# A Mamba block with a feed-forward branch: a reordered prologue before the first step of the recurrence

## The diff under test

The slots are set anew. Of the jobs with negative slots, these move behind step 0's start: five of eight UP tiles, one of two GT tiles, the first UT tile of chunk 1, its normalization and transposes, and the second softplus. In the prologue the three first input weights and the taps are loaded ahead of the other constants, the residual's load (acc) comes later, the first UT matmul waits for each part of xnT alone, and the layernorm's statistics go tile by tile. TensorE transposes the identity 56 times first. For chunk 0, VectorE takes over the small RMS work from GpSimd but the power, and for the first softplus the Relu from ScalarE and the addition from GpSimd. VectorE does u of a tile between the first tap and the others, and the slots of u in chunk 0 come one half-step later (-55 for -56). Positive slots change most up to about 140, the later ones by a few half-steps.

```diff
 SLOT = {
...
-    "UP": (-32, -29, -20, -18, -11, -10, -5, -1, 0, 4, 8, 13, 18, 21, 40, 40, 44, 44, 51, 52, 59, 60, 68, 73, 74, 79, 82, 83,
+    "UP": (-32, -29, -20, 1, 2, 8, 11, 12, 15, 19, 24, 27, 32, 32, 54, 56, 58, 60, 68, 73, 77, 77, 83, 84, 88, 93, 94, 99, 115,
...
-    "UT.u": (-56, -53, -50, -47, -43, -40, -37, -34, 3, 13, 20, 27, 48, 57, 65, 73, 160, 164, 174, 182, 187, 207, 216, 223,
+    "UT.u": (-55, -52, -49, -45, -42, -39, -36, -34, 18, 26, 35, 45, 63, 72, 82, 90, 160, 164, 174, 182, 187, 207, 216, 223,
...
-    "WD": (-66, -62,),
+    "WD": (-66, -64,),
...
-    "soft": (-23, -18, 37, 69, 101, 132, 165, 199, 237, 260, 293, 325, 377, 389, 431, 463,),
+    "soft": (-24, 2, 43, 69, 103, 132, 165, 199, 240, 261, 293, 326, 375, 389, 427, 459,),
...
         def _(sp):
             for t in range(TT):
                 sp.dma_start(xin[:, t], x[0][:, t]).then_inc(s_x0[t], 16)
+            for k in range(WINS):
+                sp.dma_start(win[:, k], w_in[WIN_ORDER[k][1], 0]).then_inc(s_win[k], 16)
+                if k == 0:
+                    sp.dma_start(cw[:], conv_w).then_inc(s_taps, 16)
+                    sp.dma_start(cb[:], conv_b).then_inc(s_taps, 16)
...
                 if h == FIRST - 10:
                     sp.dma_start(wdn16, w_dn).then_inc(s_w16, 16)
+                if h == SLOT["DTT.e"][0]:
                     sp.dma_start(acc[:], x[0]).then_inc(s_acc, 16)
...
-                    act.activation(relu[:, j], ps("Z", i)[:], ACT.Relu, bias=bias).then_inc(s_relu, 1)
+                    if k:
+                        act.activation(relu[:, j], ps("Z", i)[:], ACT.Relu, bias=bias).then_inc(s_relu, 1)
...
+                    if i == 0:
+                        act.activation(warm[:], minus_half[:, 0:1], ACT.Tanh).then_inc(s_warm, 1)
...
+                taps(h, (1,))
                 for i in now(h, "UT.u"):
...
+                taps(h, (2, 3))
...
+                for i in [i for i in now(h, "Z.e") if i < Q]:
+                    dve.wait_ge(s_abs, i + 1)
+                    dve.tensor_scalar(relu[:, i], ps("Z", i)[:], dtb[:, i:i + 1], 0.0, ALU.add, ALU.max).then_inc(s_relu0, 1)
+                if h == SLOT["soft.add"][0]:
+                    dve.wait_ge(s_soft, 2)
+                    dve.wait_ge(s_relu0, Q)
+                    dve.tensor_tensor(delta[:, 0], delta[:, 0], relu[:], ALU.add).then_inc(s_delta, 1)
...
             pe.wait_ge(s_ident, 1)
+            for k in range(BUSY):
+                pe.transpose(pY[0][:, 0:P], ident[:], ident[:])
...
-                            pe.wait_ge(s_xnT, (c + 1) * HT)
+                            if i or kind == "GT":
+                                pe.wait_ge(s_xnT, (c + 1) * HT)
+                        if i == 0 and kind == "UT":
+                            pe.wait_ge(s_xnT, part + 1)
```

More of the change, by code:

```diff
@@ L37 @@
 SLOT = {
[5 rows of a table removed]
-    "DN.a": (39, 39, 100, 100, 196, 196, 256, 256, 342, 342, 399, 399, 456, 456, 496, 496,),
-    "DTT": (-28, 80, 232, 372,),
-    "DTT.e": (-27, 81, 233, 373,),
[6 rows of a table removed]
[L52 to L63, removed]
@@ L64 @@
-    "SSM.r": (-30, 78, 228, 370,),
-    "SSM.w": (-30, 78, 227, 369,),
[5 rows of a table removed]
-    "UP.h": (-29, -26, -12, -12, -8, -7, -2, 2, 5, 7, 12, 17, 21, 24, 43, 43, 47, 50, 54, 58, 63, 66, 72, 76, 77, 82, 85, 86,
[4 rows of a table removed]
-    "UP.t": (-30, -27, -13, -13, -9, -8, -3, 1, 2, 6, 10, 15, 20, 23, 42, 42, 46, 46, 53, 54, 61, 62, 71, 75, 76, 81, 84, 85,
[4 rows of a table removed]
-    "UP.v": (-29, -26, -12, -12, -8, -7, -2, 2, 4, 7, 11, 16, 21, 24, 43, 43, 47, 49, 54, 56, 62, 64, 72, 76, 77, 82, 85, 86,
[16 rows of a table removed]
-    "UT.c": (-59, -56, -53, -50, -46, -43, -40, -37, 0, 5, 14, 23, 45, 51, 60, 66, 157, 159, 167, 176, 182, 204, 211, 216, 290,
-        295, 303, 314, 321, 346, 352, 360,),
@@ L100 @@
-    "UT.t": (-57, -54, -51, -48, -44, -41, -38, -35, 2, 11, 19, 26, 47, 56, 64, 72, 159, 163, 171, 181, 186, 206, 215, 222,
-        292, 302, 310, 317, 324, 348, 356, 364,),
-    "UT.u": (-56, -53, -50, -47, -43, -40, -37, -34, 3, 13, 20, 27, 48, 57, 65, 73, 160, 164, 174, 182, 187, 207, 216, 223,
-        293, 303, 312, 319, 326, 349, 357, 365,),
-    "WD": (-66, -62,),
[5 rows of a table added]
+    "DN.a": (55, 55, 116, 116, 196, 196, 256, 256, 340, 340, 396, 396, 451, 451, 491, 491,),
+    "DTT": (-29, 97, 234, 370,),
@@ new lines @@
+    "DTT.e": (-28, 98, 235, 371,),
[6 rows of a table added]
+    "GT.g": (0, 6, 23, 31, 66, 76, 96, 100, 121, 125, 139, 171, 203, 210, 230, 238, 244, 261, 300, 305, 324, 348, 371, 377,
+        399, 410, 430, 435, 462, 466, 478, 506,),
+    "GT.t": (-1, 5, 22, 30, 65, 75, 95, 99, 120, 124, 138, 170, 202, 209, 229, 237, 242, 260, 299, 304, 320, 347, 370, 376,
+        398, 409, 429, 434, 461, 465, 477, 505,),
+    "HD": (-66, -2, 114, 234,),
+    "LN.r": (-67, -2, 116, 253,),
+    "LN.s": (-70, -70, -69, -68, -32, -29, -26, -23, 96, 99, 104, 106, 226, 229, 236, 240,),
@@ new lines @@
+    "LN.x": (-66, -66, -66, -66, -1, -1, 0, 1, 117, 117, 117, 117, 254, 254, 254, 254,),
+    "SSM": (-38, -37, -36, -36, -35, -34, -33, -32, 90, 90, 90, 90, 90, 90, 90, 91, 224, 224, 224, 224, 224, 224, 224, 225,
+        364, 364, 364, 364, 364, 364, 364, 365,),
+    "SSM.n": (94, 229, 369,),
+    "SSM.q": (-31, 92, 226, 366,),
+    "SSM.r": (-30, 93, 228, 368,),
+    "SSM.w": (-30, 93, 227, 367,),
[5 rows of a table added]
+    "UP.h": (-29, -26, 0, 6, 7, 11, 14, 16, 19, 23, 27, 31, 35, 37, 57, 59, 62, 65, 72, 76, 81, 83, 87, 89, 92, 96, 98, 102,
[4 rows of a table added]
@@ new lines @@
+    "UP.t": (-30, -27, -1, 5, 6, 10, 13, 14, 17, 21, 26, 29, 34, 34, 56, 58, 60, 62, 70, 75, 79, 79, 85, 86, 90, 95, 96, 101,
[4 rows of a table added]
+    "UP.v": (-29, -26, 0, 6, 7, 11, 14, 15, 19, 22, 27, 30, 35, 36, 57, 59, 62, 64, 71, 76, 80, 83, 86, 89, 91, 96, 98, 102,
[16 rows of a table added]
+    "UT.c": (-59, -56, -53, -50, -46, -43, -40, -37, 13, 19, 26, 38, 60, 66, 77, 84, 157, 158, 167, 176, 182, 204, 210, 216,
+        287, 290, 301, 311, 318, 344, 350, 358,),
+    "UT.t": (-57, -54, -51, -48, -44, -41, -38, -35, 17, 25, 34, 44, 62, 71, 80, 89, 159, 163, 171, 181, 186, 206, 215, 222,
+        289, 295, 307, 314, 321, 346, 354, 362,),
@@ L105 @@
+    "UT.u": (-55, -52, -49, -45, -42, -39, -36, -34, 18, 26, 35, 45, 63, 72, 82, 90, 160, 164, 174, 182, 187, 207, 216, 223,
+        290, 297, 309, 316, 323, 347, 355, 363,),
+    "WD": (-66, -64,),
     "WE": (521, 521, 521, 521, 521, 521, 523, 523,),
     "WE.a": (522, 522, 522, 524,),
-    "WO": (139, 139, 139, 140, 141, 142, 143, 144, 147, 147, 147, 148, 149, 150, 151, 152, 267, 267, 267, 268, 269, 270, 271,
-        272, 281, 281, 281, 282, 283, 284, 285, 286, 400, 401, 402, 403, 404, 405, 406, 407, 418, 418, 418, 419, 420, 421, 422,
-        423,),
@@ L110 @@
[L110 to L113, removed]
-    "XH.l": (-39, -38, -37, -36, 89, 90, 91, 93, 247, 249, 251, 254, 383, 384, 387, 389,),
-    "XT": (-65, -65, -65, -63, -8, -7, -6, -6, 114, 114, 116, 118, 265, 273, 275, 275,),
-    "XT.e": (-64, -64, -64, -62, -7, -6, -5, -5, 115, 115, 117, 119, 266, 274, 276, 276,),
-    "YB": (37, 40, 69, 72, 101, 102, 133, 134, 165, 166, 197, 199, 229, 231, 261, 264, 293, 294, 325, 326, 360, 364, 389, 392,
-        426, 428, 457, 460, 485, 488, 517, 518,),
@@ L119 @@
-    "YB.y": (39, 42, 71, 74, 103, 104, 135, 136, 167, 168, 199, 201, 231, 233, 263, 266, 295, 296, 327, 328, 364, 367, 391,
[3 rows of a table removed]
-    "Z.e": (-25, -24, -21, -19, 34, 36, 67, 68, 98, 100, 130, 131, 162, 164, 194, 198, 235, 236, 258, 259, 290, 292, 322, 324,
-        375, 376, 386, 388, 427, 430, 460, 462,),
-    "du1": (-21, -16, 40, 72, 104, 135, 168, 202, 245, 263, 296, 328, 380, 395, 434, 466,),
-    "soft": (-23, -18, 37, 69, 101, 132, 165, 199, 237, 260, 293, 325, 377, 389, 431, 463,),
-    "soft.add": (-22, -17, 38, 70, 102, 133, 166, 200, 241, 261, 294, 326, 378, 391, 432, 464,),
@@ L128 @@
-    "ud": (-48, -47, 6, 7, 38, 39, 70, 71, 102, 103, 134, 135, 166, 168, 198, 200, 230, 231, 262, 263, 295, 296, 327, 327, 358,
+    "WO": (140, 140, 140, 140, 141, 142, 143, 144, 147, 147, 147, 148, 149, 150, 151, 152, 265, 265, 265, 265, 266, 267, 268,
+        269, 278, 278, 278, 278, 279, 280, 281, 282, 397, 398, 399, 400, 400, 401, 402, 403, 415, 415, 415, 415, 416, 417, 418,
+        419,),
+    "WO.a": (146, 146, 154, 154, 271, 271, 284, 284, 405, 405, 421, 421,),
+    "WP": (492, 492, 492, 493, 494, 495, 498, 498, 498, 498, 499, 500,),
@@ new lines @@
+    "WP.a": (497, 497, 502, 502,),
+    "XH": (-60, 100, 241, 380,),
+    "XH.l": (-39, -38, -37, -36, 101, 101, 103, 112, 245, 247, 249, 251, 381, 382, 385, 387,),
+    "XT": (-65, -65, -65, -63, 7, 7, 9, 9, 122, 124, 126, 127, 264, 270, 272, 272,),
+    "XT.e": (-64, -64, -64, -62, 8, 8, 10, 10, 123, 125, 127, 128, 265, 271, 273, 273,),
```

(116 more changed lines are left out.)

## What the kernel has to compute

```python
x = hidden_states                       # 2 x 1024 x 512
xn = layernorm(x)
u, gate = split(xn @ W_in.T)            # 2 x 1024 channels
u = silu(causal_conv4(u) + conv_b)
dt, B, C = rmsnorm each of split(u @ Wx.T, [32, 16, 16])
delta = softplus(dt @ Wdt.T + dt_bias)
state = exp(delta * A) * state + (delta * u) * B    # over time, 16 states a channel
y = sum_n(state * C) + u * D_param
a = (y * silu(gate)) @ W_out.T
f = (silu(xn @ W_gate.T) * (xn @ W_up.T)) @ W_down.T   # 1792 wide, fp16 weights
out = x + a + f
```

## Baseline

| | before |
|---|---|
| time, median of 3 runs | 1257.3 us (1254.83 to 1261.62) |
| profiled execution, its own time | 1260.66 us |
| its span | 1258.9 us |
| PE, PEld busy | 1101.0, 717.6 us (87%, 57%) |
| DVE, POOL, ACT busy | 1026.0, 1019.3, 646.1 us (82%, 81%, 51%) |
| mean granted clock of TensorE | 0.964 |

### Its profile

One profiled execution on the slowest core, in us unless ns is written; L12 is line 12 of the kernel. 1 busy time (PEld: TensorE's weight loads), 2 busy tenths in 40 slices (PEclk: granted clock), 3 DMA queues, 4 the chain that ended last, 5 costly groups with the idle time before them and its releaser, 6 DMA issues.

```text
span 1258.9 us, 18744 instructions
## 1 busy us (share of the span) xinstructions
PE 1101.0 (87%) x5712; PEld 717.6 (57%) x5712; DVE 1026.0 (82%) x1284; ACT 646.1 (51%) x1150; POOL 1019.3 (81%) x627
## 2 busy tenths in 40 slices
PE   4878988889877978997889998789898999999998
PEld 2445645566555546465755655555675565667654
DVE  2626977988698988979996888986987788979985
ACT  3364536565566346464575546463545645545421
POOL 4053978889899978878899988888889987988883
PEclk9978999989998999999999999989998999999999
DMA  7334674646555774655466685647545777675674
GB/s 271 121 120 150 183 220 160 193 149 199 188 193 195 235 254 164 199 198 179 151 206 215 201 285 179 197 144 233 176 159 180 219 233 268 213 245 190 218 240 147
DMA packets 131683, 247.66 MB, mean 197 GB/s; under 512 B 15456, under 2 KB 15584, under 8 KB 130560
## 3 DMA queue, kind: packets, MB, share of 16 engines
q10 hardware_dynamic: 72576, 132.15, 33.5%
q1 hardware_dynamic: 59008, 114.32, 27.0%
HBM read 238.28 MB, written 8.13 MB: 196 GB/s over the span
## 4 chain that ended last, share of the span: by engine, by line
PE 31%; DVE 14%; issue 9%; ACT 6%; ACTq 1%; DMA 1%; POOL 0%; DVEq 0%; SPq 0%
PE pS L904 11%; DVE unit L702 7%; PE pS L916 6%; PE pY L828 6%; PE pS L852 4%; DVE unit L692 3%; ACT pA L536 2%; PE pS L892 2%; PE pS L863 1%; DVE v L769 1%; DVE conv L728 1%; ACT delta L630 1%; ACT L536 1%; DVE hf L778 1%; DVE gs L741 1%
## 5 line engine op out<-in xcount | busy, mean ns | idle before, releaser
L445 POOL TENSOR_TENSOR unit<-unit,crow 128x1024 f32<-128x1024 f32 x256 | 604.2, 2360 | 109.9 <-ACT state L544 63.4
L536 ACT ACTIVATE pA<-delta,amat 128x512 f32<-128x512 f32 x512 | 352.6, 691 | 290.2 <-DVE unit L702 285.3
L702 DVE TENSOR_TENSOR_SCAN unit<-pA,state,unit 128x512 f32<-128x512 f32 x256 | 322.4, 1276 | 48.4 <-ACT pA L536 20.0
L702 DVE TENSOR_TENSOR_SCAN unit<-pA,unit 128x512 f32<-128x512 f32 x256 | 307.5, 1216 | 49.5 <-ACT pA L536 41.6
L436 POOL TENSOR_TENSOR unit<-du,brow 128x512 f32<-128x512 f32 x256 | 326.2, 1274 | 14.2 <-PE pY L828 11.2
L828 PEld LDWEIGHTS pY<-ident,unit 128*128 128x128 f32 x2048 | 248.4, 145 | 131.2 <-issue 106.5
L828 PE MATMUL pY<-ident,unit 128*128 128x128 f32 x2048 | 292.5, 278 | 16.6 <-POOL unit L445 16.6
L852 PE MATMUL pS<-xnT,win 128*128 128x512 f32 x512 | 249.0, 627 | 38.0 <-DVE hf L778 21.9
L892 PE MATMUL pS<-xhi,wgu 128*128 128x256 f16 x896 | 210.0, 280 | 24.9 <-DVE hf L778 11.1
L904 PE MATMUL pS<-wd,hf 128*128 128x512 f32 x448 | 213.3, 605 | 10.7 <-DVE hf L778 8.9
L892 PE MATMUL pS<-xlo,wgu 128*128 128x256 f16 x896 | 209.5, 280 | 0.0
(11 more groups left out here) (83 smaller groups left out, 790.5 us busy)
## 6 DMA issues: line engine op xcount, KB each, us to landing
brow<-b_rows ACTq DMA_DIRECT2D x252, 256.0 KB, 3.7
crow<-c_rows ACTq DMA_DIRECT2D x252, 256.0 KB, 4.2
wgu<-w_gu SPq DMA_DIRECT2D x112, 256.0 KB, 4.1
wd<-wdn_rows SPq DMA_DIRECT2D x112, 256.0 KB, 4.7
wd<-w_out SPq DMA_DIRECT2D x68, 256.0 KB, 4.9
win<-w_in SPq DMA_DIRECT2D x64, 256.0 KB, 5.2
acc<-x SPq DMA_DIRECT2D x4, 1024.0 KB, 7.3
xin<-x SPq DMA_DIRECT2D x3, 1024.0 KB, 5.0
```

The lines of the kernel that those rows point to most:

```text
L445: pool.tensor_tensor(unit[:, s % UNITS], unit[:, s % UNITS], crow[:, s % CROWS].unsqueeze(1).broadcast_to([P, Q, T]), ALU.mult).then_inc(s ...
L536: act.activation(pA[j][:], delta[:, k % 2, j], ACT.Exp, scale=amat[:, Q * p + j, n:n + 1]).then_inc(s_exp[j], 1)
L702: dve.tensor_tensor_scan(unit[:, s % UNITS, j], pA[j][:], unit[:, s % UNITS, j], first, ALU.mult, ALU.add).then_inc(s_scan[j], 1)
```

## Measured

The kernel now needs 0.9% more time.

The changed kernel takes 1270.04 us (median of 5 runs, 1267.48 to 1271.4) against 1257.3 us: ratio 1.009, 95% interval [1.0067, 1.0113]. It is slower by 0.9%, although the recurrence starts earlier. The profiled execution took 1271.4 us.

What follows compares the result with a forecast made beforehand. The prediction took only the order of the work to bound the kernel where the change acts. It summed 1257.3 - 26 (earlier step 0) + 10 (longer steps) = 1241 us, with a range of 1226 to 1253 us.

Steps and rivals of the forecast that it cites:

- a start of the recurrence 26 us earlier: Prologue: step 0 was to start about 26 us earlier, mostly from moving work out from before the first scan.
- What separates the first softplus from the first scan: End of the prologue: about 23 us of work moves behind step 0; some 4 us must stay.
- The rest of the prologue: Prologue up to the first softplus: gives less, about 3 us at the softplus, input tiles ending within 3 us of before.
- the softplus itself would gain 3 us: First softplus: the 2.34 us add goes from GpSimd to VectorE and Relu runs beside Abs, together about 3 us.
- the input tiles would end within 3 us of before: Prologue's input tiles: early weights and warm TensorE help the first; the fourth's weight still waits behind large stores; within 3 us.
- The 10 us given back to moved work: Recurrence loop, engines about 88% busy: moved work, some 18 us of TensorE plus a softplus, returns 10 us as longer steps.
- The way to slower that was named: First 64 steps return all 26 us and the second softplus stalls step 1's decays some 8 us: 1265 us; slower 0.06.

## Review

### Why the prediction was wrong

The prediction was 1241 us, with a range of 1226 to 1253 us, from a start of the recurrence 26 us earlier less 10 us for work moved into it. The change took 1270.0 us, 12.7 us more than before.

**The main cause is that the change re-set the slots far behind the prologue as well, and the new late slots make the middle of the recurrence stall.** A slot is the half-step of the recurrence at which the table lets an engine do a job; step s begins at half-step 2s. The kernel before with only the slots from half-step 200 on taken from the change took 1278.4 us against 1258.5. The changed kernel with those slots put back took 1255.5 us instead of 1270.0. The loss shows in steps 112 to 136: 103.84 us before, 120.78 us after, 103.82 us with the old late slots. This is the step that failed: the prediction's sum had no term for these slots. It treated their shifts, mostly of 1 to 7 half-steps, as neutral, though every engine's program follows the order of the table. In that stretch VectorE waited 7.8 us in front of an unfinished output projection, whose read-out now stood 6 half-steps behind its first matmuls instead of 7 (before, it waited 2.8 us at the same read-out, just behind the stretch), and the scans waited 11.7 us for decays, 7.5 before.

**What separates the first softplus from the first scan: right.** The prediction said that some 23 us of other work between the two would go and 4 stay. Before, 26.8 us lay between the end of the sum (78.17 + 2.34 = 80.51) and the first scan (107.33). After, the sum ends at 82.68 + 1.23 = 83.91 and the scan starts at 86.14, so 2.2 us stay and 24.6 go.

**The rest of the prologue: mis-sized by about 6 us.** The prediction said that the softplus itself would gain 3 us and that the input tiles would end within 3 us of before. The tanh of the last input tile came 5.2 us later (65.45 and 60.29 us), and only 1.8 us of it were won back up to the end of the softplus sum, which came 3.4 us later than before. So step 0 started 21.2 us earlier instead of 26. The early weights brought the first tile forward, but the fourth still began at 37.14 us (before 36.78), behind the large stores, as forecast. Then two things came on top, seen in the next two groups of rows.

Stretches of TensorE around the fourth tile, first before, then after (columns: start:end length, PE, PEld, DVE, ACT, POOL, clock, DMA share, GB/s):

```profile
33.20:36.80 3.60, 0.02 (x1) 0.05 (x1) 2.77 (x4) 1.42 (x4) 0.00 (x0) 1.00 1.05 395
36.80:40.50 3.70, 3.70 (x9) 1.77 (x10) 0.87 (x2) 0.61 (x2) 0.00 (x0) 1.00 0.07 25
```

```profile
22.80:37.10 14.30, 0.01 (x1) 0.00 (x0) 3.57 (x6) 2.02 (x5) 6.21 (x5) 0.58 1.02 366
37.10:43.30 6.20, 6.16 (x9) 2.73 (x10) 0.00 (x0) 0.01 (x1) 0.00 (x0) 0.60 0.13 46
```

TensorE had finished three tiles early, then had nothing to do for 14.3 us, and ran the fourth tile mostly at the lower of its levels, 1.2 GHz (granted clock 0.60): 6.20 us instead of 3.70. So the 56 transposes at the start warmed an engine that cooled again before the tile that mattered. The Trainium skill, "TensorE: Matmul & The Clock Gate", in its Part 1 on the clock gate, says that the clock stands at one of two levels by how busy the engine has been; this trace agrees, with 0.60 behind the idle time and 1.00 in the stretch from 43.3 us on.

The tanh of the seventh and the eighth tile on ScalarE, first before, then after:

```profile
56.48 0.60 ACT L597 ACTIVATE sig_u<-pS 128x512 f32<-128x512 f32 x1 [2.40 <-DVE pS L728]
60.29 0.60 ACT L597 ACTIVATE sig_u<-pS 128x512 f32<-128x512 f32 x1 [2.40 <-DVE pS L728]
```

```profile
61.17 0.60 ACT L617 ACTIVATE sig_u<-pS 128x512 f32<-128x512 f32 x1 [2.87 <-DVE pS L740]
65.45 0.60 ACT L617 ACTIVATE sig_u<-pS 128x512 f32<-128x512 f32 x1 [2.87 <-DVE pS L740]
```

A tile takes 4.28 us instead of 3.81 now that u stands between the next tile's first tap and the others: before, VectorE did u while ScalarE prepared the next tile. Neither effect was undone alone, so their shares are read from the traces, not from a run.

**What the prediction didn't see at the start.** The 21.2 us by which step 0 started earlier shrank to 13.4 at step 1, mostly since the weight of the first gate tile was queued on SyncE behind the wait for the B and C rows, which the recurrence reads. With that load issued 12 half-steps earlier, and nothing else, step 1 started 19.0 us earlier than before, and the changed kernel took 1263.5 us instead of 1270.0.

**The 10 us given back to moved work: not refuted.** With both the old late slots and the early gate weight, the kernel took 1248.7 us beside 1258.4 us, 9.7 us faster. Its step 1 started 18.6 us earlier than before, so by the medians some 9 us come back, an estimate from one trace's start. That trace itself lost only 3 us of its lead between step 1 and step 255, but it is of the fastest of six executions (1244.8 us). One place is plain: from step 56 to 64 TensorE was busy 35.90 of 35.90 us after the change, 19.15 of 28.08 before, and the change lost 7.8 us there. All six traced kernels with the change's own slots before half-step 200 lost 7.8 us there. GpSimd was busy nearly throughout as well, and no run separates the two engines.

**The way to slower that was named** was that the first 64 steps would give all 26 us back and the second softplus would stall step 1 by 8 us more, for 1265 us. The time came near it, but by luck and not in that way: step 64 still started 7.9 us earlier than before, and the change fell behind only after step 120.

Still open is which of the late slots cost what. On the old prologue those of half-steps 200 to 263 alone cost 6.0 of 19.9 us; on the new one, putting 264 and later back gained 6.9 us and 300 and later 7.2 us, and all from 200 on 14.5. The normalization that the change bunches in one half-step wasn't the main cause: with its old slots in chunks 2 and 3 the changed kernel took 1275.3 us, 5.3 us more.

### What to carry to other kernels

When a table sets the order of work on every engine, a change of its start that re-computes the whole table is two changes; time the new start with the old rest, and the old start with the new rest, before judging either. An earlier start is worth what is left of it at a step far down, so compare the start of the same step in both traces all along the kernel. When work is moved behind a point, look for what else its queue now puts in front of it: here a weight load behind a wait for rows, and a tanh in front of a decay.

### What was not expected of the hardware

TensorE's first input tile took 6.30 us before the change in a stretch for which the granted clock reads 1.00, and the fourth one, with the same records, 3.70 us at 1.00. The first stretch was preceded by the 16 transposes and 3.45 us without work:

```profile
19.70:26.00 6.30, 6.30 (x9) 2.73 (x10) 0.00 (x0) 0.03 (x1) 6.30 (x5) 1.00 0.81 290
```

In the trace the first tile's records start 0.85 to 0.98 us apart until 24.1 us and 0.43 us apart behind 24.9 us. The fourth tile after the change shows the same two spacings, and there the column does fall, to 0.60. So early in this kernel the durations tell the level better than that column.

The other surprise is the spread between executions. Four kernels whose programs are the same up to half-step 200 (the change, and the three with slots from 200, 264 or 300 on put back) started step 56 between 9.3 and 15.7 us earlier than before in their traces. Steps 24 to 56 took them 147.30 to 152.85 us at granted clocks of 0.95 to 0.93 (before: 142.31 us at 0.98); whether the clock is the cause isn't shown. The ten executions with 264 on put back ran from 1255.2 to 1271.5 us. So a few us between two single traces say little, and the main cause above rests on medians.
